# The recurrent layer's TensorE turn: products of decay and key mixes placed ahead of the group norm's centring

## What was changed

The block that computes the mixes of decay and key, with its wait for `th5`, moves ahead of `centred(t)`. No operation is added, removed or resized; only TensorE's order differs, and only in turns that have both a group `f` and a group `t`.

```diff
-            if t:
-                centred(t)
             if f:
                 pe.wait_ge(s["th5"], f.n + 1)
                 mixes((MIX_W, MIX_K))
+            if t:
+                centred(t)
             if m:
                 bonus(m)
             if t:
```

## The program it belongs to

```python
xxx = tanh((xa + sx * maa_x) @ maa_w1).reshape(b, l, 5, DM)
xxx = einsum('blfd,fde->blfe', xxx, maa_w2)
xm  = xa[:, :, None] + sx[:, :, None] * (maa_stack + xxx)
xk, xw, xv, xr, xg = (xm[:, :, j] for j in range(5))
...
m  = og.mean(-1, keepdims=True)                 # group norm of the scan's output, per head
va = ((og - m) ** 2).mean(-1, keepdims=True)
og = ((og - m) / sqrt(va + 1e-05)).reshape(b, l, e) * gn_w + gn_b
x1 = x + og * g @ Wo.T
```

## Where the time went without the edit

| what | value |
|---|---|
| median of the runs | 643.47 us |
| the profiled execution's own time | 642.26 us |
| its span in the profile | 640.4 us |
| TensorE busy | 543.2 us (85%) |
| VectorE busy | 490.7 us (77%) |
| ScalarE busy | 340.3 us (53%) |
| GpSimd busy | 333.8 us (52%) |
| chain that ended last | PE 46%, DVE 18%, POOL 15%, issue 8%, ACT 6%, DMA 5% |
| mean granted TensorE clock | 0.935 of full speed |

### Its profile

How to read it: one execution, slowest core, us unless ns; L and a number is a source line. 1 busy time by engine, 2 the same in 40 slices (tenths; PEclk the granted TensorE clock), 3 DMA queues, 4 the chain that set the end, 5 groups by cost and what they waited for, 6 DMA issues and landing times.

```text
span 640.4 us, 11810 instructions
## 1 busy us (share of the span) xinstructions
PE 543.2 (85%) x3936; PEld 292.8 (46%) x3936; DVE 490.7 (77%) x1022; ACT 340.3 (53%) x662; POOL 333.8 (52%) x363
## 2 busy tenths in 40 slices
PE   2388999898989889898688779899998999997976
PEld 1223333333333222233245455566666666664655
DVE  5687898898888858536763368798989898989862
ACT  4114888788878658584241423446454545443234
POOL 3435544566654410123323484868686868786612
PEclk9855999999999869699989889899999999999999
DMA  7955676667766882445711726372736362626200
GB/s 223 248 123 125 162 195 171 165 159 196 208 170 154 185 202 60 139 149 168 197 34 51 116 51 97 70 114 69 112 73 111 72 106 61 108 59 112 54 1 33
DMA packets 97115, 78.47 MB, mean 123 GB/s; under 512 B 11520, under 2 KB 91936, under 8 KB 97056
## 3 DMA queue, kind: packets, MB, share of 16 engines
q1 hardware_dynamic: 92288, 71.17, 48.9%
q10 hardware_dynamic: 4768, 6.56, 3.7%
HBM read 31.30 MB, written 29.36 MB: 95 GB/s over the span
## 4 chain that ended last, share of the span: by engine, by line
PE 46%; DVE 18%; POOL 15%; issue 8%; ACT 6%; DMA 5%; SPq 2%; POOLq 0%; ACTq 0%; DVEq 0%
PE bank L155 8%; PE bank L177 8%; PE bank L1066 6%; PE bank L1084 4%; POOL xn L352 4%; DVE g_S L1495 4%; DVE mx L283 2%; POOL g_a L951 2%; PE bank L1094 2%; DMA g_vbc<-g_v 2%; PE bank L162 2%; DVE g_S L1501 2%; PE bank L202 2%; PE bank L196 2%; PE bank L204 2%
## 5 line engine op out<-in xcount | busy, mean ns | idle before, releaser
L283 DVE TENSOR_REDUCE mx<-bank 128x2 f32<-128x512 f32 x256 | 168.3, 684 | 36.7 <-PE bank L155 31.6
L228 ACT ACTIVATE prob<-bank 128x512 f32<-128x512 f32 x256 | 147.2, 603 | 51.6 <-PE bank L162 48.7
L155 PE MATMUL bank<-KS,QS 48*128 48x256 bf16 x512 | 103.0, 298 | 29.9 <-DVE mx L283 10.0
L162 PE MATMUL bank<-QS,KS 50*128 50x256 bf16 x512 | 100.2, 288 | 0.6 <-ACT prob L228 0.3
L177 PE MATMUL bank<-prob,VA 128*32 128x256 f32 x1024 | 87.9, 417 | 0.4 <-ACT prob L228 0.4
L155 PEld LDWEIGHTS bank<-KS,QS 48*128 48x128 bf16 x512 | 30.4, 97 | 113.0 <-DVE mx L283 66.1
L1495 DVE TENSOR_TENSOR_SCAN g_S<-bank,g_a 128x256 f32<-128x256 f32 x128 | 77.4, 664 | 3.8 <-ACT bank L1423 2.3
L951 POOL TENSOR_TENSOR g_a<-g_vbc,g_k 128x1016 f32<-128x1016 f32 x32 | 75.0, 2343 | 0.0
L344 POOL TENSOR_TENSOR parts<-rest,zero 128x512 bf16<-128x512 f32 x16 | 16.7, 1042 | 100.9 <-DVE rest L309 100.9
L976 POOL TENSOR_TENSOR g_xm<-g_z,g_xa 128x256 f32<-128x256 f32 x80 | 59.9, 776 | 0.0
L1501 DVE TENSOR_TENSOR g_S<-g_S,g_r 128x1024 f32<-128x1024 f32 x32 | 44.0, 1374 | 0.4
(11 more groups left out here) (182 smaller groups left out, 1078.5 us busy)
## 6 DMA issues: line engine op xcount, KB each, us to landing
g_vbc<-g_v SPq DMA_DIRECT2D x126, 128.0 KB, 3.9
raw_scratch<-raw SPq DMA_DIRECT2D x16, 512.0 KB, 3.4
stack_scratch<-parts SPq DMA_DIRECT2D x32, 192.0 KB, 2.9
QS<-stack_scratch SPq DMA_DIRECT2D x32, 192.0 KB, 3.7
KS<-stack_scratch SPq DMA_DIRECT2D x32, 192.0 KB, 4.6
xin<-in_x_ctx ACTq DMA_DIRECT2D x16, 256.0 KB, 3.1
stack_scratch<-parts SPq DMA_DIRECT2D x32, 128.0 KB, 2.7
q_scratch<-qkvT SPq DMA_DIRECT2D x16, 128.0 KB, 4.0
```

Of the source, the lines that this page charges most:

```text
L155: m = nc.tensor.matmul(SM[s % 2][:, a * T:(a + 1) * T], QS[b.slot][rows, 2 * tp + a, qb * 128:(qb + 1) * 128], KS[b.slot][rows, 2 * tp + a ...
L162: m = nc.tensor.matmul(SC[u % 2][:, a * T:(a + 1) * T], KS[cur.slot][rows, 2 * tp + a, kb * 128:(kb + 1) * 128], QS[cur.slot][rows, 2 * tp ...
L228: nc.scalar.activation(prob[u % NPROB][:, :, :].rearrange("p a t -> p (a t)"), SC[u % 2][:, :], ACT.Exp, scale=1.0 / math.sqrt(D0)).then_i ...
L283: nc.vector.tensor_reduce(mx[:, qb, NTILE * hh + 2 * tp:NTILE * hh + 2 * tp + 2], SM[hh][:, :].rearrange("p (a t) -> p a t", a=2), AX_X, A ...
```

## Expected

The prediction took TensorE to bound the head of a steady turn. Five turns losing 0.2 us each, waiting for ScalarE before variance, added 1.0 us, to 644.5 us, range 642.7 to 646.3.

## Timing with the edit

Run time went up by 0.67%.

Over 20 runs of each kernel the median went from 640.73 us to 643.09 us, 2.4 us (0.37%) more. The ratio of the runs is 1.0067, 95% interval 1.004 to 1.0094: slower, by less than 1%. The means of the 20 runs differ by 3.3 us, 643.76 beside 640.47 us, and another 19 runs of the kernel before, taken with the experiments, have a median of 642.35 us.

A forecast was written before the change was run, and what follows sets the result against it.

The forecast's parts named there:

- TensorE bounds the head of the turn, and delay there reaches the end: Head of a steady turn: TensorE's blocks run back to back, so variance's delay passes to gate product, ScalarE and key projection.
- VectorE's earlier start brings nothing: VectorE's mix operations start sooner by 1.16 us idle time; no gain at the end, as GpSimd's own earlier work holds it.
- I put this at 0.2 us a turn: Before variance: centring ends 1.06 us later, so variance waits for ScalarE's two passes, ending at 436.10 us; 0.2 us a turn.
- The strongest way to a slower end: TensorE, stopped for the squares, also restarts weight loads: 0.5 us in each of five turns, 646.0 us; slower by over 0.3%: 0.24.
- Five turns and the first one hidden: Of six turns with both blocks, the first hides the loss in TensorE's 3 us wait for GpSimd's additions; five remain.
- The sum: Whole kernel: 5 x 0.2 = 1.0 us more, to 644.5 us; within 0.3% given 0.66.

## Afterwards

### Why the prediction was right on the mechanism and short on its size

The main cause of the slower time: with the mixes put ahead, TensorE's centring ends later, and variance, the block next but one, has to wait for ScalarE. It reads ScalarE's squares of the centred values, but its semaphore is raised only by a copy that ScalarE makes behind them. Between centring and variance now stands the bonus product alone, where the mixes and the bonus stood before. This costs 0.38 us in each steady turn of the recurrent layer (32.63 us instead of 32.25 us), and there are five such turns, 1.9 us. It was shown from two sides: with the same order but variance released by the squares themselves, 0.49 us earlier, a turn took 32.26 us; with the bonus product moved ahead as well, so that nothing covered ScalarE's passes, a turn took 33.50 us and the kernel 646.54 us, beside 642.35 us of the kernel before in the same session. With the early release in the old order, where variance never waited, a turn took 32.25 us as before.

- **TensorE bounds the head of the turn, and delay there reaches the end: right.** The 0.38 us were lost between the first block and the gate product (4.79 us instead of 4.41 us) and nothing of it was given back within the turn. In TensorE's list the gate's projection stands behind variance, and it started only behind it, so it did not fill the gap.
- **VectorE's earlier start brings nothing: right.** It lost its 1.16 us of idle time ahead of the mix operations and idled 1.15 us ahead of the reciprocal, waiting for ScalarE's square roots behind variance. (The prediction said that VectorE waits for variance further down anyway; in the profile of before it had no idle time at the reciprocal, and waited 0.16 us for the product that spreads its result and 0.41 us for the output projection.) GpSimd's additions began at 435.85 us, where they had begun at 435.95 us, since GpSimd was busy with its own product until then.
- **"I put this at 0.2 us a turn", for the wait of variance: the step that failed, by its size.** It measured 0.38 us. The estimate carried over the durations that blocks had in the old order. The parts, from the chains of before and after: centring took 1.94 us instead of 1.73 us (+0.21); ScalarE's two passes with the hand-overs took 1.16 us (435.08 to 436.24 us) where the bonus had taken 1.06 us (+0.10); variance took 0.63 us instead of 0.56 us (+0.07), as in the other order in which it had to wait, while without a wait it took 0.56 us in the new order too. Sum 0.38 us. Centring's first weight load no longer started ahead: behind channel mixing's values product it began 0.22 us before centring's first product (431.81 and 432.03 us); behind the mixes, both began at 433.07 us. That this is what made centring longer is a reading, which all five profiles fit: centring took 1.73 or 1.74 us where its load ran ahead, 1.92 or 1.94 us where it did not.
- **The strongest way to a slower end, half a microsecond a turn from restarted weight loads behind the wait, was partly what happened.** But the restart that mattered was not that one, worth 0.07 us; it was the one at the start of centring, 0.21 us, which put the squares off. Restarts as such cost nothing here: with the wait taken out, the same products in the new order took 32.26 us a turn, since the bonus gained behind centring what centring had lost.
- **Five turns and the first one hidden: right, as far as profiles show.** In the profile of before TensorE waits 3.13 us for GpSimd in the first of the six turns. With the bonus moved ahead as well, where a turn loses most, it still waits 2.28 us for GpSimd there, so nothing of the delay got past it. The profile of the change itself does not show that wait: at a granted clock of 0.72 (392 to 404 us) centring took 3.78 us instead of 1.99 us, TensorE was late, and variance's weight load stood idle 0.38 us, beside 0.71 us in a steady turn, so little was lost to ScalarE there. The start of the steady turns can't settle it for other executions, as the same gate product starts between 430.31 and 437.74 us in the five profiles.
- **The sum.** 5 x 0.2 = 1.0 us was forecast, 0.16%, with the odds on a change within 0.3% (0.66); 5 x 0.38 = 1.9 us was read from the chain, and the medians differ by 2.4 us, 0.37%, a rise to which the forecast gave 0.24. That the forecast of 644.5 us lies only 1.4 us from the median of 643.09 us is partly luck: it started from three runs (643.47 us) that were themselves 2.7 us above the median of the 20 runs of before, and its rise was 1.4 us too small, so the two errors partly cancel. Whether there is a loss beyond the five turns stays open: single runs of the kernel before scatter from 632.88 to 647.28 us, and the median after the change lies 2.4 us above one set of runs of before and 0.7 us above another.

### What to carry to other kernels

When two independent blocks of an in-order engine are swapped, look at what another engine owes between the delayed block and its reader: the blocks in between are the cover, and here 2.1 us of it (mixes and bonus, two times 1.06 us) became one bonus, 0.86 us behind centring, against 1.1 us of ScalarE's work. On paper the margin came out near zero (the bonus to end at 436.04 us, ScalarE's copy at 436.10 us); measured it was a loss of 0.38 us, since the block that had been delayed grew longer behind its new neighbour, and the hand-overs and a slower start of the reader came on top. Durations read from a trace hold for the order in which they were read. Ask also what the reader really needs: a semaphore raised by the pass that it reads, instead of the pass behind it, took the whole wait away.

### What was not expected of the hardware

A block's first weight load ran ahead of its product only behind certain blocks. Where both blocks load 128 rows and 128 columns (channel mixing's values to centring; centring to bonus in the new order) the next load began about 0.22 us before its product, with no idle time. Into the mixes, which load 32 rows, and out of them, the load came 0.33 us after the one before it had ended, and the product started with it; from the bonus to variance, which loads all 128 rows but 32 columns, it was the same (435.97 us before the change). A block's duration in the chain went with it: centring 1.73 us or 1.94 us, the bonus 1.06 us or 0.86 us. The Trainium skill, "TensorE: Matmul & The Clock Gate", section "The mechanism" of its part on row and column tiling, says that weight loads overlap with products in flight only when their row group differs. The trace here disagrees with that sentence: the overlap across blocks is seen where both use all rows and all columns, and is missing where either changes. The same section also lets a load go ahead into a background weight buffer, which would allow what is seen; no run here tells the two apart.

The granted clock of single runs after the change lay between 0.919 and 0.972, and the time did not follow it: 643.91 us at 0.961 and 642.72 us at 0.927. What a dip costs depended on whether the products that it hit were in the chain: in the stretch behind the steady turns, the profile of the changed order with the early release has no dip and took 73.09 us; four profiles have a dip there to 0.86 over 12 us, and took 73.21 to 73.62 us in three of them, among them the profile after the change, and 75.23 us in that of before, where values and centring were hit in the chain.
